# Window attention block: residual input loaded in four pieces during attention, later maxima transposed inside the first scores

**Trace summary.** One profiled execution on the slowest core, in us unless ns is written; L12 is line 12 of the kernel. 1 busy time (PEld: TensorE's weight loads), 2 busy tenths in 40 slices (PEclk: granted clock), 3 DMA queues, 4 the chain that ended last, 5 costly groups with the idle time before them and its releaser, 6 DMA issues.

```text
span 6594.7 us, 232861 instructions
## 1 busy us (share of the span) xinstructions
PE 5486.0 (83%) x92944; PEld 3607.1 (55%) x92944; DVE 5117.1 (78%) x8688; ACT 3705.1 (56%) x5618; POOL 2127.7 (32%) x1804
## 2 busy tenths in 40 slices
PE   4888888888888888888788887888887888888887
PEld 2655655655655555556455565555555555555555
DVE  4787787777787777777778778777787787777777
ACT  3555555555555555555555555555555555555555
POOL 0232342332332332332323323233233232332333
PEclk8989989989899989899899899999999999899998
DMA  3434434344344344344344443444434434344342
GB/s 75 76 73 86 75 76 85 73 80 80 74 83 77 76 82 77 74 83 77 70 76 76 80 76 75 81 73 82 77 75 81 76 73 84 70 82 77 75 81 51
DMA packets 358638, 506.64 MB, mean 77 GB/s; under 512 B 93864, under 2 KB 270585, under 8 KB 351650
## 3 DMA queue, kind: packets, MB, share of 16 engines
q1 hardware_dynamic: 357794, 492.95, 41.0%
HBM read 133.62 MB, written 50.33 MB: 28 GB/s over the span
## 4 chain that ended last, share of the span: by engine, by line
PE 57%; issue 15%; DVE 14%; ACT 7%; DMA 3%; SPq 1%; POOL 1%; DVEq 1%; ACTq 0%; POOLq 0%
PE ps L371 16%; PE ps L554 6%; DVE mx L1037 6%; PE ps L586 6%; PE ps L636 5%; PE ps L580 4%; PE ps L510 4%; PE ps L388 4%; DMA q_stack<-nm 3%; PE ps L656 3%; DVE arena L1016 2%; PE ps L395 2%; DVE r L1119 2%; PE ps L560 2%; PE ps L677 2%
## 5 line engine op out<-in xcount | busy, mean ns | idle before, releaser
L1059 DVE TENSOR_TENSOR arena<-arena 128x704 f16<-128x704 f32 (+1 forms) x1024 | 1113.9, 1126 | 371.3 <-ACT arena L875 365.4
L1193 POOL TENSOR_TENSOR arena<-arena 128x448 f16<-128x448 f32 (+1 forms) x1024 | 1232.7, 1226 | 420.4 <-ACT arena L875 417.5
L875 ACT ACTIVATE arena<-ps 128x1152 f32<-128x1152 f32 (+1 forms) x1024 | 944.3, 968 | 672.5 <-PE ps L554 638.4
L1203 POOL TENSOR_TENSOR z<-y,bq 96x512 f16<-96x512 f16 x256 | 285.2, 1114 | 3209.1 <-ACT y L926 3200.0
L1037 DVE TENSOR_REDUCE mx<-ps 128x3 f32<-128x432 f32 x2048 | 1113.0, 600 | 203.7 <-PE ps L510 196.4
L848 ACT CAST arena<-ps 96x512 f16<-96x512 f32 (+2 forms) x1216 | 726.4, 603 | 915.8 <-PE ps L371 883.3
L1016 DVE TENSOR_TENSOR arena<-ps,arena 96x512 f16<-96x512 f32 (+2 forms) x1216 | 787.8, 670 | 411.7 <-ACT arena L848 411.2
L554 PE MATMUL ps<-q_stack,k_stack 128*128 128x64 f16 x12288 | 579.5, 213 | 347.5 <-issue 212.4
L510 PEld LDWEIGHTS ps<-k_stack,q_stack 106*64 106x64 f16 x12288 | 421.2, 112 | 784.2 <-DVE mx L1037 540.1
L510 PE MATMUL ps<-k_stack,q_stack 106*64 106x144 f16 x12288 | 652.8, 237 | 178.6 <-DVE mx L1037 125.4
L586 PE MATMUL ps<-v_main,arena 128*64 128x33 f16 x24576 | 673.4, 189 | 92.3 <-issue 91.5
(11 more groups left out here) (131 smaller groups left out, 11498.1 us busy)
## 6 DMA issues: line engine op xcount, KB each, us to landing
q_stack<-arena SPq DMA_DIRECT2D x1920, 64.0 KB, 2.3
k_stack<-arena SPq DMA_DIRECT2D x1152, 99.0 KB, 4.2
x_in<-in_x_strips SPq DMA_DIRECT2D x390, 192.0 KB, 2.5
x_res<-in_x_queries SPq DMA_DIRECT2D x64, 768.0 KB, 5.8
y_strips<-y_sb SPq DMA_DIRECT2D x256, 192.0 KB, 2.2
q_stack<-arena SPq DMA_DIRECT2D x768, 48.0 KB
v_left<-v_tmp SPq DMA_DIRECT2D x512, 51.0 KB, 1.9
x_in<-in_x_strips SPq DMA_DIRECT2D x65, 36.0 KB, 1.7
```

Source lines behind the costliest of these rows:

```text
L875: activation(p32[q % NPS][:, cols].rearrange("p (b n) -> p b n", b=len(banks)), ps[:, banks[0]:banks[0] + len(banks), 0:H * 64], ACT.Exp). ...
L1059: tt(p_lo[q % NPS][:, cols], p32[q % NPS][:, cols], hi[:, cols], ALU.subtract).then_inc(plo_dve, 1)
L1193: tt(p_lo[q % NPS][:, cols], p32[q % NPS][:, cols], hi[:, cols], ALU.subtract)\
```

**Starting point.**

- median of 3 runs: 6612.52 us (6602.06 to 6618.13)
- the profiled execution's own time: 6596.54 us
- its span in the profile: 6594.7 us
- mean granted TensorE clock: 0.919 of full speed
- TensorE busy: 5486.0 us, 83%
- VectorE busy: 5117.1 us, 78%
- ScalarE busy: 3705.1 us, 56%
- GpSimd busy: 2127.7 us, 32%
- chain that ended last: PE 57%, issue 15%, DVE 14%, ACT 7%, DMA 3%

**Task.**

```python
# x: (2, 96, 256, 256), NCHW
x = x + conv(_ln_c(x))           # window attention, residual from x itself
t = _to_tokens(x)
t = t + ffn(_ln_t(t))            # 96 -> 384 -> 96, float8 operands
x = _from_tokens(t, x)

# conv: 8x8 query windows, 12x12 keys around them, 6 heads of 16
attn = jnp.einsum('bqd,bkd->bqk', qs * SCALE, ks) + rel_pos_emb(...)
attn = jax.nn.softmax(attn, axis=-1)
out = jnp.einsum('bqk,bkd->bqd', attn, vs)
out = proj_w @ out + proj_b
```

**Modification.** The residual is no longer loaded by one DMA at the end of a strip. Four DMAs of a quarter each are issued during the same strip's attention, each behind one of the last four chunks of the next input; the last strip, which loads no next input, issues its four after the loop. VectorE waits for four counts per strip where it waited for one. Separately, the transposition of the second group of maxima and the wait ahead of it come between the two parts of quad 0's scores, and ScalarE negates them between the two exponentials of quad 0.

```diff
@@ sync: load_x_during_attn, load_residual
                     sp.wait_ge(exp_done, nth(i, 2 * QUADS, 2 * c + 1))
                     load_x_chunk(i + 2, c)
-
-            def load_residual(i):
-
-                sp.dma_start(x_res[0:C, :], x_queries[i, :, :]).then_inc(xres_loaded, 16)
+                    if c >= NK - NQ:
+                        load_residual(i, c - NK + NQ)
+
+            def load_residual(i, f):
+
+                cols = slice(f * N, f * N + N)
+                sp.dma_start(x_res[0:C, cols], x_queries[i, :, cols]).then_inc(xres_loaded, 16)
...
-            load_residual(0)
             sp.wait_ge(ln_xc, NL)
...
                 store(i)
-                load_residual(i + 1)
                 load_valid(i + 2)
                 stack_max(i + 1)
+            for f in range(NQ):
+                load_residual(STRIPS - 1, f)
             store(STRIPS - 1)
@@ tensor: attn
                         scores(i, q, 0)
-                        scores(i, q, 1)
                         if q == 0:
                             pe.wait_ge(ln_xn, nth(i + 1, NL, NL))
                             transpose_maxima(i, 1)
+                        scores(i, q, 1)
@@ scalar: attn
                         banks = S_BANKS[part]
+                        if q == 0 and part == 1:
+                            maxima(i, 1)
                         activation(p32[q % NPS][:, cols].rearrange("p (b n) -> p b n", b=len(banks)),
                                    ps[:, banks[0]:banks[0] + len(banks), 0:H * 64], ACT.Exp).then_inc(exp_done, 1)
-                    if q == 0:
-                        maxima(i, 1)
@@ vector: outp
-                    dve.wait_ge(xres_loaded, 16 * nth(i, 1, 1))
+                    dve.wait_ge(xres_loaded, 16 * nth(i, NQ, NQ))
```

**Effect.** New time over old: 1.0049, so close to no change.

The change made the kernel slower by half a per cent. Its median is 6636.12 us over 18 runs (6616.43 to 6672.92), against 6603.76 us over 18 runs of the kernel before; the ratio is 1.0049, with a 95% interval of 1.0037 to 1.0061. The prediction was 6556 us, in a range of 6515 to 6605.

The account below looks back on a forecast made before the run. The prediction put TensorE's wait for the later maxima on the path, as TensorE feeds the exponentials. Its terms, 64 + 5 - 12 = 57 us gained, gave 6556 us, between 6515 and 6605.

Parts of the forecast that it names:

- What the early transposition gains: Start of each attention strip: TensorE's wait for the later maxima shrinks, resuming near 3065.5; 1.0 us per strip, 64 us.
- The step that missed: First quad of attention: ScalarE can negate the transposed maxima at about 3062.5, 1.2 us earlier, so their DMA lands 1.2 us earlier.
- What the residual's move costs: Residual pieces moved into attention: about 5 us gained at the old place, 12 us taken off for gaps and smaller-wait strips.
- gaps of the instruction stream that the pieces lengthen: Attention: if TensorE's issue gaps are its instruction stream arriving by DMA, pieces may lengthen them; within the 12 us taken off.
- The way to the other side: Attention: early transposition gains nothing, pieces lengthen gaps 0.4 us a strip, 26 us, giving 6638 us; slower by over 0.3%: 0.10.
- What the residual's old place cost: Residual's 768 KB ahead of the first maxima's DMA: moving them clears that stretch, but those maxima seldom hold TensorE; about 5 us.

**Why the prediction was wrong.**

**The main cause.** The change is slower because the residual's 768 KB, put into the second half of attention, lengthen TensorE's issue gaps there, and behind the longer gaps the granted clock falls to half (0.50) while TensorE goes through the end of attention and the projections; half-clock time there is 184 us over 61 strips, and none before. With the residual pieces alone the kernel took 6649.48 us against 6591.61 us (ratio 1.0103); with the transposition alone it took 6523.52 us (0.9894); and the full change with the pieces cut to 1/32 of their bytes, at the same places and in the same number, took 6525.24 us against 6593.12 us (0.9887). The bytes are the whole loss. That they act by way of the gaps and the clock is read from the traces.

**What the early transposition gains: the size was right, one step in it was not.** The prediction said that TensorE waits 1.72 us a strip for the later maxima, that the transposition can start at the end of the issue gap, and that 1.0 us a strip, 64 us, is gained. Alone it gained 68 us (6591.61 less 6523.52). In its trace the wait for that DMA fell from 123.8 to 40.9 us. The step that missed is ScalarE's: it was to negate the maxima 1.2 us earlier. In the changed kernel it negates them 1.64 us after the first exponential and 2.19 us before the change (means of 61 strips), so 0.55 us earlier, as its program now has the wait for the first quad's second scores ahead of the negation. The maxima's DMA therefore still ends 35 of TensorE's waits (72 before), and TensorE resumes with the third quad 0.84 us earlier (4.51 for 5.35) and not 1.0. With the transposition alone, from the first to the ninth exponential a strip took 11.73 us in place of 13.02, 1.3 us less, and 0.3 us of that was given back in the rest of attention.

**What the residual's move costs: the step that failed.** The prediction gave 5 us for clearing the end of the strip and took off 12 us for the pieces in attention, and for strips with smaller waits: a net cost of 7 us. Measured, the move alone costs 58 us between the medians (6649.48 less 6591.61) and 1.0%, 68 us, by the ratio, and put on top of the transposition it costs about 100 us (the ratios 1.0049 and 0.9894 are 1.55% apart, of 6600 us). The mechanism had been named, gaps of the instruction stream that the pieces lengthen, but nothing was put down for the clock. The added length of the gaps is in fact small. From the ninth exponential to the end of attention the issue gaps are 1.82 us a strip before and 1.91 us after (1.79 with the transposition alone); their number is smaller and each is longer. What was left out is the half clock behind the longer gaps. In the 22 us from the fifth exponential on, gaps of 1.5 us or more are 0 in the kernel before, 25 with the residual pieces alone and 38 with both, and the half-clock stretches that begin 15 to 28 us after the first exponential are in 0, 17 and 35 of 61 strips. The 1.5 us is where the counting was cut and not a measured limit: in the changed kernel 31 of the 36 strips with such a gap had the stretch and 4 of the other 25; with the pieces alone it was 12 of 25 and 5 of the other 36. From the ninth exponential to the output projection, the changed kernel's 35 strips with the stretch took 32.96 us and the other strips 30.56 us; 2.40 us in 35 strips are 84 us, most of the 100. The issue gaps themselves differ by only 0.17 us between the two groups (2.49 and 2.32 us a strip). A smaller part, 0.34 us a strip or 21 us, was lost between the first and the ninth exponential (12.07 us, and 11.73 with the transposition alone); what it comes from was not looked into.

**The way to the other side.** The prediction's rival had the early transposition gain nothing and the gaps grow by 0.4 us a strip, for 6638 us. The measured 6636.12 us is next to it by chance only: the transposition gained its 68 us, the gaps from the ninth exponential on grew by 0.1 us a strip, and the loss by the clock made the cost four times the 26 us that the rival had.

**What the residual's old place cost.** The prediction counted 5 us for clearing it. No such gain shows: with the residual pieces alone, removing the 768 KB ahead of the first maxima's DMA left the stretch from the output projection to the next strip at 57.55 us against 57.48 before.

**Why the gaps hang on the transfers.** In the kernel before, a gap ends 1.40 us (median; 1.24 to 1.51 us for 8 in 10) after a packet of the instruction queue ends, and in the changed kernel 1.42 us (1.27 to 1.53). The gaps also sit at fixed places of the program: in all 32 counted strips of the second image there is one before the same group of matmuls, 1.00 us on the mean before and 1.41 us after the change. Both speak for TensorE waiting there for instructions. The queue's 828 packets carry 13.57 MB, 16 KB each. The Trainium skill's page "Runtime: NRT & Kernel Launch", section "Instruction fetch mechanics", says that the sequencer fetches its program by a DMA queue of its own in blocks of 16 KiB, and that crossing a block is mostly hidden. The size agrees; mostly hidden it is not here, where the gaps take 1.8 us of the last 11.2 us of attention. The data that moved from 8 to 24 us after the first exponential were 51 KB a us before and 96 KB a us after.

**Why both together cost more than the sum.** The product of the two single ratios is 0.9996, and the change measured 1.0049, a difference clear of the intervals. With the transposition early, TensorE reaches the ninth exponential 1 us sooner (12.07 us after the first, 13.02 before); gaps of 1.5 us or more rose from 25 to 38, strips with the fall from 17 to 35. That the earlier arrival is why the pieces and the fetches collide more was not tried by itself, and stays open.

**What else stays open.** The instruction packets themselves are hardly slower, 1.13 us median against 1.11 us. So the delay must lie before a packet starts; whether in the request or in its queueing behind data, the profile does not show. And that the long gap, and not another effect of the transfers, takes the clock down rests on the order in the traces and on these counts: no kernel was run that has the gaps without the transfers. The Trainium skill's page "TensorE: Matmul & The Clock Gate", section "Part 1: The HAM clock gate", says that the clock is set by how busy the array has lately been and gives two states, 1.2 and 2.4 GHz; the traces agree on the two, with 0.50 and 1.00 alone.

**What to carry to other kernels.**

A stretch with a low DMA share is not free for more transfers if TensorE has issue gaps in it: look whether the gaps end a constant time after instruction packets, and try bulk loads where TensorE's program has few instructions per us: here the same four pieces issued behind the last exponential, under the projections, gave 6546.27 us against 6593.12 us, where in the second half of attention they turned the gain into a loss. Judge a longer gap not by its own length but by the granted clock of the 20 us behind it. And test the parts of a change apart: here one part gained 1.1% alone, the other cost 1.0% alone and 1.55% on top of the first, and the sum hid both.

**What the runs showed of the hardware.**

- 0.1 us more issue gap in a strip, in fewer and longer pieces, went with 184 us of half-clock time from the end of attention on (sum over 35 strips, 0 us before). With the residual pieces alone, one gap of 1.91 us was followed by 17.1 us at half clock with TensorE busy all the time.
- TensorE's issue gaps in attention follow the bytes in flight, not the number of DMAs: the same 256 pieces with 1/32 of the bytes gave 6 gaps of 1.5 us or more, and the full ones 38.
- Twice the same loop body did not answer alike: over the second image's strips the change took 102.84 us a strip (101.33 before), over the first image's 100.07 us (100.13 before). The gaps sit at other places of the program in the two loops, and 24 of the 35 strips with the late fall are the second image's. Why there, was not tried.
